# Bias products joined over the tiles of a projection, and the bf16 parts of queries and keys written once and copied by GpSimd

## The diff under test

The bias product of a projection is made once for all its tiles, with the bias row repeated along the columns. For layers 1 and 2 its operands have 128 rows: a row of ones over 127 rows of zeros, and the bias row over 127 rows of zeros; the zeros are written by memsets of GpSimd and VectorE and the bias row comes by a DMA of its own. ScalarE writes the high and the middle part once; GpSimd copies high to two more slots and middle to one more, and the transposes wait for these copies too. The rest of the keys of the second context shares the buffer of the first. The zeros of the spins are 256 columns, read twice. The DMA of the first query block is issued ahead of the identity. The orders of all four engines and many banks are new. In PE_TEXT the spins ahead of the first projection go from 13 to 14, and those of the whole program from 30 to 29; the second query projection comes ahead of the first transposes.

```diff
--- before.py
+++ after.py
 PE_TEXT = """
-spin.8@7 spin.5@0 proj.k.ctx0@0 spin.1@1 proj.q.0@1 spin.7@2 turn_k.ctx0.0@2 turn_k.ctx0.1@3 turn_q.0.0@4 turn_q.0.1@5
-proj.q.1@6 a.0.12@7 a.0.10@0 a.0.2@1 a.0.7@2 a.0.11@3 a.0.8@4 a.0.6@5 a.0.3@7 a.0.13@1 a.0.5@2 proj.k.ctx2@5 a.0.4@4 a.0.0@2
...
+spin.6@7 spin.8@0 proj.k.ctx0@0 spin.1@1 proj.q.0@1 spin.5@2 proj.q.1@2 turn_k.ctx0.1@3 turn_q.0.0@4 turn_k.ctx0.0@5
+turn_q.0.1@6 v.ctx0@7 a.0.0@0 a.0.6@1 a.0.4@3 a.0.7@2 a.0.5@4 a.0.1@5 a.0.3@6 a.0.10@0 a.0.13@7 a.0.2@3 a.0.9@6 proj.k.ctx2@5
...
 POOL_TEXT = """
...
-zeros.v_self zeros.self zeros.ctx2 tails.ctx0 beta x0_bias tails.ctx2 root.0 next_rows.0 root.1 next_rows.1 root.2
-next_rows.2 root.3 next_rows.3 root.4 next_rows.4 exp_logits.0 exp_gap.0 root.5 next_rows.5 last_root.0 exp_logits.1
-exp_gap.1 last_root.1
+copy_high.k.ctx0 copy_middle.k.ctx0 copy_middle.q.0 copy_high.q.0 zeros.ctx2 copy_middle.q.1 copy_high.q.1 tails.ctx0
+zeros.v_self zeros.self x0_bias copy_middle.k.ctx2 beta copy_high.k.ctx2 tails.ctx2 root.0 next_rows.0 copy_high.k.self0
+copy_middle.k.self0 copy_high.q.2 copy_middle.q.2 root.1 next_rows.1 copy_high.q.3 copy_middle.q.3 copy_high.k.self1
+copy_middle.k.self1 root.2 next_rows.2 copy_high.q.4 copy_middle.q.4 root.3 next_rows.3 copy_high.q.5 copy_middle.q.5 root.4
+next_rows.4 exp_logits.0 exp_gap.0 root.5 next_rows.5 exp_logits.1 exp_gap.1 last_root.0 last_root.1
...
-        biases = sb("biases", [1, 2 * NL, P])
+        biases = sb("biases", [1, 2, P])
         one_row = sb("one_row", [1, P])
+        late_biases = sb("late_biases", [P, 2 * (NL - 1), P])
+        late_one = sb("late_one", [P, P])
...
-        warm = sb("warm", [P, S], BF16)
+        warm = sb("warm", [P, 2 * P], BF16)
...
-        rest_of.update({("k", "self1"): rest_of["k", "self0"], ("k", "ctx2"): sb("rest_k2", [P, 2 * P])})
+        rest_of.update({("k", "self1"): rest_of["k", "self0"], ("k", "ctx2"): rest_of["k", "ctx0"]})
...
                 sp.dma_start(first[:, :], ins["first"]).then_inc(first_in, 16)
+                sp.dma_start(second[:, :], ins["second"]).then_inc(second_in, 16)
                 sp.dma_start(ident16_in[:, :], ins["ident16"]).then_inc(ident16_ready, 16)
-                sp.dma_start(second[:, :], ins["second"]).then_inc(second_in, 16)
...
-                act.dma_start(biases[:, :, :], ins["biases"].rearrange("o (r d) -> o r d", d=P)).then_inc(bias_in, 16)
+                act.dma_start(biases[:, :, :], ins["biases"][:, 0:2 * P].rearrange("o (r d) -> o r d", d=P)).then_inc(bias_in, 16)
                 act.dma_start(cols[:, :], ins["cols"]).then_inc(vec_in, 16)
+
+                act.wait_ge(late_zero, 1)
+                act.dma_start(late_biases[0:1, :, :], ins["biases"][:, 2 * P:].rearrange("o (r d) -> o r d", d=P)).then_inc(late_bias_in, 16)
...
-                    to = by_token(what, key)[:, :, at:at + 3 * HD].rearrange("p h (s e) -> p h s e", s=3)
-                    src = at_bank("proj", what, key)[:, 0:wide(what, key)].rearrange("p (h o e) -> p h o e", o=1, e=HD)
-                    act.copy(to, src.to_broadcast([P, wide(what, key) // HD, 3, HD])).then_inc(done["high"], 1)
+                    src = at_bank("proj", what, key)[:, 0:wide(what, key)].rearrange("p (h e) -> p h e", e=HD)
+                    act.copy(by_token(what, key)[:, :, at:at + HD], src).then_inc(done["high"], 1)
 
                 def middle(what, key):
-
                     act.wait_ge(done["rest"], NTH["rest", what, key])
-                    parts = by_token(what, key)
-                    if what == "k":
-                        to = parts[:, :, 0:SLOT].rearrange("p h (s e) -> p h s e", e=4 * HD)[:, :, :, HD:2 * HD]
-                    else:
-                        to = parts[:, :, 2 * HD:6 * HD].rearrange("p h (s e) -> p h s e", e=2 * HD)[:, :, :, HD:2 * HD]
-                    src = rest_of[what, key][:, 0:wide(what, key)].rearrange("p (h o e) -> p h o e", o=1, e=HD)
-                    act.copy(to, src.to_broadcast([P, wide(what, key) // HD, 2, HD])).then_inc(done["middle"], 1)
+                    at = HD if what == "k" else 3 * HD
+                    src = rest_of[what, key][:, 0:wide(what, key)].rearrange("p (h e) -> p h e", e=HD)
+                    act.copy(by_token(what, key)[:, :, at:at + HD], src).then_inc(done["middle"], 1)
...
+                before = mine(pool.memset(late_one[:, :], 0.0))
+                pool.wait_ge(pool_step, before)
+                pool.memset(late_one[0:1, :], 1.0).then_inc(late_one_set, 2)
+                pool.wait_ge(late_one_set, 2)
...
+                def copy_high(what, key):
+
+                    pool.wait_ge(done["high"], NTH["high", what, key])
+                    at = 3 * HD if what == "k" else HD
+                    src = by_token(what, key)[:, :, at - HD:at].rearrange("p h (o e) -> p h o e", o=1)
+                    to = by_token(what, key)[:, :, at:at + 2 * HD].rearrange("p h (o e) -> p h o e", o=2)
+                    pool.tensor_copy(to, src.to_broadcast([P, wide(what, key) // HD, 2, HD])).then_inc(done["copy_high"], 1)
+
+                def copy_middle(what, key):
+
+                    pool.wait_ge(done["middle"], NTH["middle", what, key])
+                    at = HD if what == "k" else 3 * HD
+                    pool.tensor_copy(by_token(what, key)[:, :, 5 * HD:6 * HD], by_token(what, key)[:, :, at:at + HD])\
+                        .then_inc(done["copy_middle"], 1)
...
+                dve.memset(late_biases[:, :, :], 0.0).then_inc(late_zero, 1)
...
+                    if key == "ctx2":
+                        dve.wait_ge(done["low"], NTH["low", "k", "ctx0"])
...
-                    if once(pe, "one"):
-                        pe.wait_ge(one_set, 1)
-                    if once(pe, "bias"):
-                        pe.wait_ge(bias_in, 16)
                     dst = take()
-                    bias = biases[:, 2 * l + (what == "k"), :]
-                    for t in range(wide(what, key) // P):
+                    nt = wide(what, key) // P
+                    for t in range(nt):
                         rows_in = rows_of_queries(key, t) if what == "q" else source_of_keys(key, t)
-                        to = dst[:, t * P:(t + 1) * P]
-                        pe.matmul(to, rows_in, weight(l, 1 if what == "k" else 0), start=t == 0, stop=False, skip_group_check=True)
-                        last = pe.matmul(to, one_row[:, :], bias, start=False, stop=True, skip_group_check=True)
+                        pe.matmul(dst[:, t * P:(t + 1) * P], rows_in, weight(l, 1 if what == "k" else 0), start=t == 0, stop=False,
+                                  skip_group_check=True)
+                    at = int(what == "k")
+                    if l == 0:
+                        if once(pe, "bias"):
+                            pe.wait_ge(one_set, 1)
+                            pe.wait_ge(bias_in, 16)
+                        one, bias = one_row[:, :], biases[:, at:at + 1, :].to_broadcast([1, nt, P])
+                    else:
+                        if once(pe, "late bias"):
+                            pe.wait_ge(late_one_set, 2)
+                            pe.wait_ge(late_bias_in, 16)
+                        at += 2 * (l - 1)
+                        one, bias = late_one[:, :], late_biases[:, at:at + 1, :].to_broadcast([P, nt, P])
+                    last = pe.matmul(dst[:, 0:nt * P].rearrange("p (t d) -> p t d", d=P), one, bias, start=False, stop=True,
+                                     skip_group_check=True)
                     last.then_inc(done["proj"], 1)
...
                 def turn_keys(key, t):
-                    pe.wait_ge(done["middle"], NTH["middle", "k", key])
+                    pe.wait_ge(done["copy_high"], NTH["copy_high", "k", key])
+                    pe.wait_ge(done["copy_middle"], NTH["copy_middle", "k", key])
...
                 def turn_queries(u, t):
-                    pe.wait_ge(done["middle"], NTH["middle", "q", u])
+                    pe.wait_ge(done["copy_high"], NTH["copy_high", "q", u])
+                    pe.wait_ge(done["copy_middle"], NTH["copy_middle", "q", u])
...
                 def spin(n):
-                        pe.matmul(dst[:, :], warm[:, 0:P], warm[:, :], start=True, stop=True, skip_group_check=True)
+                        pe.matmul(dst[:, :].rearrange("p (t d) -> p t d", t=2), warm[:, 0:P],
+                                  warm[:, :].rearrange("p (o d) -> p o d", o=1).to_broadcast([P, 2, 2 * P]), start=True, stop=True, skip_group_check=True)
```

More of the change, by code:

```diff
@@ L106 @@
 PE_TEXT = """
-spin.8@7 spin.5@0 proj.k.ctx0@0 spin.1@1 proj.q.0@1 spin.7@2 turn_k.ctx0.0@2 turn_k.ctx0.1@3 turn_q.0.0@4 turn_q.0.1@5
-proj.q.1@6 a.0.12@7 a.0.10@0 a.0.2@1 a.0.7@2 a.0.11@3 a.0.8@4 a.0.6@5 a.0.3@7 a.0.13@1 a.0.5@2 proj.k.ctx2@5 a.0.4@4 a.0.0@2
-a.0.1@7 a.0.9@1 v.ctx0@2 v.ctx2@7 a.0.15@1 a.0.14@4 turn_max.0.0@6 turn_q.1.1@2 turn_q.1.0@1 b.0.1@4 b.0.3@0 b.0.8@3 a.1.11@6
```

(70 more changed lines are left out.)

## The computation

```python
def attention(q_in, k_in):              # 16 heads of 8, three times
    q, k, v = q_in @ wq + bq, k_in @ wk + bk, k_in @ wv + bv
    a = softmax(where(mask, q @ k.T / sqrt(8), -inf))
    return (a @ v) @ wo + bo
x = layernorm(x + attention(x, ctx_1024))      # layer 0, masked context
x = layernorm(x + attention(x, x))             # layer 1, causal
x = layernorm(x + attention(x, ctx_1024))      # layer 2
p = softmax(x @ router_w + router_b)
share = softmax(top_k(p, 2)) scattered over 8 experts
h = gelu(x @ w1[e] + b1[e])
x = layernorm(x + sum_e share[e] * (h @ w2[e] + b2[e]))
```

## The kernel as it stood

| | |
|---|---|
| time, median of three | 147.82 us |
| profiled execution, its own time | 149.24 us |
| its span, slowest core | 147.5 us (cores 143.9 to 147.5) |
| TensorE busy | 135.2 us, 92% |
| VectorE busy | 89.0 us, 60% |
| ScalarE busy | 82.5 us, 56% |
| GpSimd busy | 33.6 us, 23% |
| granted TensorE clock, mean of a core | 0.945 to 0.988 |
| share of the chain that ended last | TensorE 60%, VectorE 15%, issue 11%, ScalarE 10%, GpSimd 2% |

### Its profile

How to read it: one execution, slowest core, us unless ns; L and a number is a source line. 1 busy time by engine, 2 the same in 40 slices (tenths; PEclk the granted TensorE clock), 3 DMA queues, 4 the chain that set the end, 5 groups by cost and what they waited for, 6 DMA issues and landing times.

```text
span 147.5 us, 3661 instructions; the slowest of 8 cores (143.9 to 147.5 us)
## 1 busy us (share of the span) xinstructions
PE 135.2 (92%) x1392; PEld 101.0 (68%) x1392; DVE 89.0 (60%) x276; ACT 82.5 (56%) x197; POOL 33.6 (23%) x79
## 2 busy tenths in 40 slices
PE   6999987999999989999999999989987799999980
PEld 2457567744755756686568876656975699999970
DVE  5028869997560599788995177359653135443542
ACT  4054257851993751785239935535999636591800
POOL 8599870000112003000002100303140002260001
PEclk9999965999999999999999999999999599888997
DMA  4259899940000000000000000000000000000000
GB/s 81 79 131 257 203 310 306 298 140 5 4 4 0 0 0 4 0 0 4 0 0 4 0 4 2 4 0 0 2 4 0 4 0 0 0 18 4 0 2 18
DMA packets 4803, 6.99 MB, mean 47 GB/s; under 512 B 937, under 2 KB 2481, under 8 KB 4786
## 3 DMA queue, kind: packets, MB, share of 16 engines
q1 hardware_dynamic: 4496, 6.73, 16.8%
q10 hardware_dynamic: 290, 0.03, 0.2%
HBM read 6.63 MB, written 0.13 MB: 46 GB/s over the span
## 4 chain that ended last, share of the span: by engine, by line
PE 60%; DVE 15%; issue 11%; ACT 10%; POOL 2%; POOLq 0%; ACTq 0%; DVEq 0%
PE bank L1061 11%; DVE neg_max L723 8%; PE bank L1038 6%; PE bank L1117 6%; PE bank L933 5%; PE bank L1125 4%; PE bank L932 4%; PE bank L1007 4%; PE bank L1141 4%; ACT probs L492 4%; PE bank L980 3%; PE bank L992 2%; PE bank L950 2%; PE bank L1042 2%; PE bank L966 2%
## 5 line engine op out<-in xcount | busy, mean ns | idle before, releaser
L723 DVE TENSOR_REDUCE neg_max<-bank 128x2 f32<-128x308 f32 (+2 forms) x72 | 34.8, 541 | 4.0 <-PE bank L1007 3.1
L492 ACT ACTIVATE probs<-bank 128x512 f32<-128x512 f32 x48 | 26.3, 608 | 10.2 <-PE bank L1038 6.3
L625 POOL TENSOR_TENSOR rstd<-var_eps,minus_half 128x1 f32<-128x1 f32 (+1 forms) x6 | 3.6, 607 | 65.0 <-DVE var_eps L787 65.0
L1117 PE MATMUL bank<-x_t,w 128*128 128x128 f32 x128 | 17.3, 291 | 0.0
L1117 PEld LDWEIGHTS bank<-x_t,w 128*128 128x128 f32 x128 | 16.2, 204 | 0.4 <-issue 0.3
L524 ACT ACTIVATE long_q_tok<-bank,cols 128x128 f32<-128x128 f32 x32 | 9.1, 373 | 7.2 <-PE bank L1117 7.2
L1141 PE MATMUL bank<-warm 128*128 128x512 bf16 x30 | 10.2, 469 | 1.2 <-DVE warm L663 1.2
L1061 PE MATMUL bank<-probs,v_ctx 128*32 128x256 f32 (+1 forms) x128 | 8.7, 346 | 2.4 <-ACT probs L492 1.6
L1007 PE MATMUL bank<-k_ctx,q_a 128*128 128x308 bf16 x48 | 9.6, 302 | 0.4 <-DVE q_a L714 0.3
L1038 PE MATMUL bank<-q_b,k_self 128*128 128x128 bf16 x96 | 9.4, 219 | 0.3 <-DVE q_b L741 0.2
L1125 PE MATMUL bank<-w,long_q_tok 128*128 128x128 f32 x64 | 9.4, 302 | 0.0
(11 more groups left out here) (166 smaller groups left out, 259.4 us busy)
## 6 DMA issues: line engine op xcount, KB each, us to landing
w<-in_e_w SPq DMA_DIRECT2D x1, 2048.0 KB, 15.5
rows<-in_rows SPq DMA_DIRECT2D x1, 704.0 KB, 10.2
w<-in_w SPq DMA_DIRECT2D x1, 512.0 KB, 6.7
x<-in_x SPq DMA_DIRECT2D x1, 256.0 KB, 7.5
first<-in_first SPq DMA_DIRECT2D x1, 192.0 KB, 2.6
second<-in_second SPq DMA_DIRECT2D x1, 192.0 KB, 4.2
x_rest<-in_x_rest SPq DMA_DIRECT2D x1, 128.0 KB, 2.0
third<-in_third SPq DMA_DIRECT2D x1, 128.0 KB, 3.7
```

The lines of the kernel that those rows point to most:

```text
L492: act.activation(to, at_bank("b", u, n)[:, 0:cols_of], ACT.Exp, scale=SCALE).then_inc(done["exp"], 1)
L723: dve.tensor_reduce(neg_max[u][:, t, heads[0]:heads[-1] + 1], src, AX.X, ALU.max, negate=True)\
L1117: last = pe.matmul(dst[:, c * P:(c + 1) * P], w1[:, e, c * P:(c + 1) * P], x_t[NL][:, P * t:P * (t + 1)], start=True, stop=True)
```

## On the chip

The kernel now needs 5.2% less time.

The kernel after takes 140.22 us (median, 139.79 to 140.38) where the kernel before, timed beside it, takes 147.80 us: a ratio of 0.948 (95% interval 0.946 to 0.950), 7.6 us faster. The forecast was 145.0 us with a range of 142.4 to 148.3 us.

A forecast was written before the change was run, and what follows sets the result against it. The prediction took TensorE to bound the kernel (busy 92% of the span). From 147.8 us it took 2.1 us for the bias products and 0.7 us net for copies and start: 145.0 us, range 142.4 to 148.3 us.

The forecast's parts named there:

- a product which alternates with a one-row bias product costs more: Projections on TensorE: a product costs 0.1 us more where it alternates with a one-row bias product.
- a wait of TensorE can bring the clock down: TensorE under the new order: it waits where it had work, and the clock falls for longer, costing 4 us.
- The size of the bias term: Projections on TensorE: two-tile from 1.66 to 1.2 us, one-tile from 0.83 to 0.64 us, 3.5 us of work in all.
- The share that comes out at the end: Chain of waits: 60% of the 3.5 us counts, 2.1 us, as other stretches belong to VectorE's maxima.
- the start of the kernel: Before the first scores: second query projection ahead of the transposes, one more warm-up product; counted within the net 0.7 us.
- The copies: Part writes: ScalarE 0.37 us where 0.80, GpSimd's copy 0.37 us; q copy 0.4 us shorter, net 0.7 us with the start.
- The way to the other side: New order makes TensorE wait; a second low-clock stretch of 6 us costs 4 us: 149 us; chance of slower 0.20.

## Looking back

### Why the kernel is faster, and where the forecast failed

The measured time went from 147.80 to 140.22 us. Two causes carry it: the bias products joined over the tiles, and a gelu that no longer stands between two exponentials of ScalarE in the last layer. With the joined bias products alone the kernel before took 143.23 us, 4.5 us less. With one gelu moved behind the last exponential of unit 5, and nothing else, it took 144.53 us, 3.2 us less. That this adds up to 7.7 us, where the whole change brings 7.6 us, is in part chance: on top of the joined products and the copies, under the old orders, the same gelu brought 2.2 us (142.94 to 140.75 us), so the two share about a microsecond.

**What was right.** The forecast said that TensorE's work bounds the kernel and the projections lie on the path; that a product which alternates with a one-row bias product costs more (0.42 us for two records, where two of the value products take 0.32 us); that the kernel gets faster; and that a wait of TensorE can bring the clock down and cost more than the wait. Those held.

**The size of the bias term.** The forecast put 1.2 us for a two-tile projection and 0.64 us for a one-tile one, 3.5 us in all. The chain after shows 1.06 to 1.09 us and 0.64 us: six times 0.57 to 0.60 plus four times 0.19 us, about 4.3 us. For a one-tile projection nothing is joined; its 0.83 us became 0.64 us by the operands' going from one row to 128 alone.

**The share that comes out at the end: the step that failed first.** The forecast counted 60% of the saving, 2.1 us, since VectorE's maxima own other stretches of the chain. With the joined products alone the four stretches between the ends of units 0 and 4 became 0.97, 0.95, 0.19 and 0.20 us shorter, 2.3 us together, where the projections in them should give about 0.75, 0.75, 0.19 and 0.19 us. So nothing was lost in them. The chain of waits of before shows why. From x of unit 0 (44.8 us) to that of unit 1 it goes through the projections (L932 and L933), then VectorE's part of the keys, then the scores:

```profile
45.75 0.42 PE bank L932 x2
46.17 0.41 PE bank L933 x2
...
51.66 1.30 DVE k_self L699 x2
...
53.74 0.39 PE bank L1007
```

VectorE's stretches come after the projections in the same chain, not beside them. Ahead of the end of unit 0 stand four two-tile projections among other work, some 2.3 us of saving. There the median of the cores became 1.0 us shorter, which makes 3.3 us where 2.1 us was forecast.

The rest up to the measured 4.5 us lies in the first stretch too, on the cores that set the time. A core of before with the span that the slowest had in the timed executions (146.0 us) wrote x of unit 0 at 45.0 us, the slowest with the joined products (141.4 us) at 42.7 us, 2.3 us earlier; the four stretches behind gave 2.3 us as well, and the two last ones nothing (24.4 and 20.4 us on both). The clock fell early on both cores, but between 10 and 20 us on the one and between 20 and 30 us on the other. Before, such an early fall cost about 1.9 us (44.8 us on the cores with it, 42.9 us on those without, medians), with the joined products 0.6 us (42.6 and 42.0 us). In the kernel with only the gelu moved, which is the same up to there, it cost 1.9 us between 10 and 20 us and 0.9 us between 20 and 30 us. So a fall of the same length cost less the later it came; why it comes later with the joined products isn't shown.

**The step that was left out: ScalarE's order in the last layer.** Of the new orders the forecast's sum had only the start of the kernel; the rest it named as a risk, so the last layer stood in it at nothing. ScalarE's old list had exp.5.2, gelu.0.1, exp.5.3; the new one has the six exponentials of unit 5 in a row. In the trace of before that gelu stood between two loads of 1.28 us, TensorE waited 1.61 us for the exponential behind it, and its clock fell from 2.4 to 1.2 GHz on seven of eight cores. The stretch from unit 4 to unit 5 took 24.4 us there; with the clock up but the loads in place 22.8 us, with the gelu moved 21.1 us. So the loads and the gelu cost 1.7 us and the clock 1.6 us. The new order takes 1.3 us more off this stretch (19.8 us), and gives 0.8 us of it back in the one behind (21.2 us for 20.4 us). The other way round, a gelu of one element put ahead of the last exponential in the kernel after, with two table loads of 1.28 us, took it from 140.22 to 143.97 us. With both changes of the work under the old orders and the gelu moved the kernel took 140.75 us, so the rest of the new orders is worth about 0.5 us.

**The copies.** The forecast took 0.7 us off for ScalarE's shorter writes, mostly ahead of the first scores. ScalarE's times came as forecast (0.37 us for 0.80 us), but GpSimd took 0.61 us for two slots of high and 0.53 us for one of middle, not 0.37 us. With both changes of the work under the old orders the kernel took 142.94 us, with joined bias products alone 143.23 us; with ScalarE's copies in the kernel after 140.8 us, with GpSimd's 140.22 us. Neither difference is clear of the noise, and between the ends of units 0 and 3 the copies cost 0.9 us in the old orders and bring 0.4 us in the new ones. So the 0.7 us of the forecast's sum is not shown. ScalarE is busy for 7.7 us less, 2.6 us of it table loads and some 5 us the shorter writes, and no run shows that these 5 us shorten the kernel.

**The way to the other side.** The new order was to bring a second stretch at the low clock, 149 us. At the start the opposite came: on the slowest core a stretch at the low clock within 20 to 30 us is gone. The windows of the kernel before, then of the kernel after (busy us of each engine; the number behind POOL is the granted clock as a share of 2.4 GHz):

```profile
20.00:30.00 10.00, 9.06 (x71) 7.44 (x72) 9.04 (x23) 7.30 (x29) 1.43 (x2) 0.69 0.99 303
...
110.00:120.00 10.00, 8.39 (x104) 6.86 (x97) 3.51 (x14) 6.68 (x11) 0.00 (x0) 0.83 0.01 2
```

```profile
20.00:30.00 10.00, 8.26 (x89) 4.75 (x86) 9.47 (x22) 5.07 (x11) 5.56 (x6) 1.00 0.88 244
...
110.00:120.00 10.00, 10.00 (x92) 9.93 (x89) 4.76 (x18) 7.46 (x24) 1.48 (x4) 1.00 0.01 2
```

That early fall is not on every core: before, five of the eight (0, 2, 4, 5 and 6) had the full clock up to 50 us, and no run isolates it. A fall that the old orders didn't have came elsewhere: between the ends of units 3 and 4 three cores after, the slowest among them, took 6.2 us, the others 5.0 us. Its 1.2 us is much less than the 4 us that were feared.
